# One fp32r pass for the last key, and the output product ahead of the scores, in the layer 1 attention of a perceiver kernel on one Trainium2 core

## The chip, the core and the metric

The kernel is one launch on one core of one Trainium2 chip. The metric is the device time of that launch in microseconds (us), median of several runs; lower is better.

## The reference, cut to what matters

A batch of 32 sequences of 32 positions, width 512, goes through two layers; 257 context rows per sequence are the keys. The change lies in the cross and self attention of layer 1:

```python
# cross attention of layer 1: x (32, 32, 512), ctx (32, 257, 512)
qkm = jnp.einsum('bqd,bkd->bqk', _layernorm(x), ctx) * 512 ** -0.5
x = x + jax.nn.softmax(jnp.einsum('bqk,bkd->bqd', qkm, ctx), axis=-1)   # over d, the features
# self attention of layer 1: 2 query heads, one key and one value head, of 128
q, k, v = rope(n @ Wq.T), rope(n @ Wk.T), n @ Wv.T                    # n = _layernorm(x)
x = x + (softmax(causal(q @ k.T * 128 ** -0.5)) @ v) @ Wo.T
# mixture of experts of layer 1: the router reads _layernorm(x) @ router_w.T
```

There is no softmax between the two products of the cross attention, so the 257th key enters as one more term of a sum.

## The kernel before, in words

`build` runs five stages one after the other on the five engines: cross attention, self attention and mixture of layer 0, then `phase_layer1` (cross and self attention of layer 1 and the router's logits) and the mixture of layer 1. Between stages all engines meet at a barrier. The 1024 rows are T = 8 tiles of 128 rows (four sequences each, NB = 4).

`phase_layer1` is a software pipeline written out by hand. Each engine has a loop over periods j from -1 to 10, and in period j it does the cross attention of tile j, the projections and scores of tile j - 1, the rest of the self attention of tile j - 2, and the router's logits of tile j - 3. Each engine executes its own list strictly in order; semaphores (`made` and `free`, one pair for each of eight PSUM banks, and some named ones) tie the lists together. The tables `BANK` and `ORDER` say which product uses which bank in which order.

TensorE (PE) does in a full period, in this order: `scores(j)` (line 2007), `x_T(1, j-1)` (L1972 from l_xn), `exps_T(j-2)` (L1972 from l_sm), `scores_T(j)` (two transposes of `ls`, L2015, then one of `lsl`, L2017), `x_T(0, j+1)`, `qkv(j-1)` (L1986 and L1989), `rows_T(j-3)`, `sums(j-2)` (L2059), `linear(j)` (the last key's product, L2024, and the other 256 keys, L2029), `heads_T(j-2)` (from l_o), `rotated_T(j-1)` (from l_r), `logits(j-3)` (L1978), `head_scores(j-1)` (L2047) and `out(j-2)` (L1986 with wol and woh, L1989 with ol).

Products with weights are split: high and low halves in fp32r, a format that takes one pass where f32 takes several. `split_product` does the passes with the rows' high half first (L1986), waits until VectorE (DVE) has made the low half, and does the passes with that (L1989). For `out` the high half `oh` is made by ScalarE (ACT, L1907), the low half `ol` by DVE in `low_o` (L1805).

The 257th key is treated apart. The four sequences of a tile have different last rows, so DVE's `last_score(t)` (L1810) spreads column 256 of the scores over 32 columns with a mask (`lsl`), PE transposes that, ACT copies it (L1915), and one f32 product of 32 rows with `ctxl`, the 32 last context rows, opens the accumulation of `linear`.

DVE's list in a full period: `add_output(j-3)` (L1854) with the layernorm statistics of its result (L1783, L1785, L1787), `last_score(j)`, `low_x(j-1)` (L1801), `normed(2, j-3)` (rows for the router, L1791), `norm0(j+2)`, `rotate(j-1)` (L1827 to L1834), `heads(j-2)` (L1849), `feature_softmax(j)` (L1815 to L1819, and statistics), `low_o(j-2)`, `logits(j-3)` (L1859), `softmax(j-1)` (L1838, L1842), `normed(1, j)` (L1791). GpSimd (POOL) computes each inverse root (L1764), and ahead of that, in period 0, the low halves of the weights (L1771). `ContextInputs.load` (lines 1648 to 1654) prefetches the weights and the first keys on the SP queue while the mixture of layer 0 runs.

Of the kernel before, what the change touches and what calls it, by code (L numbers as in the profile page):

```python
# [27 lines left out]
P = 128  # L28
# [1600 lines left out]
class ContextInputs:  # L1629
# [3 lines left out]
    def __init__(self, nc, ctx, A):  # L1633
        sb = lambda name, shape: ctx.enter_context(nc.sbuf_tensor("l1_" + name, shape, F32))
        sem = semaphores(nc, ctx, "l1in_")
        self.A = A
        self.wqkv, self.wo, self.rw = sb("wqkv", [P, K, 4 * HS]), sb("wo", [P, 2, D]), sb("rw", [P, K, E])
        self.ctxl = sb("ctxl", [B, D])
        self.ctxT = sb("ctxT", [P, 2, NB, K, SKP])
        self.weights_in = sem("weights_in")  # L1640
        self.ctxT_in = [[sem(f"ctxT_in{e}{b}") for b in range(NB)] for e in range(2)]
# [6 lines left out]
    def load(self, sp):  # L1648
        for t, a in ((self.wqkv, "wqkv1"), (self.wo, "wo1"), (self.rw, "rw1")):
            sp.dma_start(t[:], self.A[a].rearrange("(k p) n -> p k n", p=P)).then_inc(self.weights_in, 16)  # L1650
        sp.dma_start(self.ctxl[:], self.A["ctx"].rearrange("b k d -> b (k d)")[:, (SK - 1) * D:SK * D]).then_inc(self.weights_in, 16)
        for j in range(2):
            for b in range(NB):
                self.load_ctxT(sp, j, j, b)


def phase_layer1(nc, core, inputs):
# [6 lines left out]
    with ExitStack() as ctx:  # L1664
# [13 lines left out]
                                                                     ("woh", [P, 2, D]), ("wol", [P, 2, D])))  # L1678
        xn, xT0 = [sb(f"xn{n}", [P, D]) for n in range(2)], sb("xT0", [P, K, P])
        xh, xl = sb("xh", [P, K, P], F32R), sb("xl", [P, K, P], F32R)  # L1680
        ls, lsl, lT = sb("ls", [P, SK]), sb("lsl", [P, 32]), sb("lT", [P, 3, P])
        fm, fs, fi, ex = sb("fm", [P, 1]), sb("fs", [P, 1]), sb("fi", [P, 1]), sb("ex", [P, D])
        t1, t2, r = sb("t1", [P, W3]), sb("t2", [P, W3]), sb("r", [P, W3])
        v = [sb(f"v{n}", [P, HS]) for n in range(2)]
# [6 lines left out]
        R = ctx.enter_context(nc.psum_tensor("l1_R", [P, 8, 512], F32))  # L1691

        weights_in = inputs.weights_in
        WEIGHTS = 16 * 4
        ctxT_in, ctxn_in = [sem(f"ctxT_in{t}") for t in range(T)], [sem(f"ctxn_in{t}") for t in range(T)]
        mhalf_set, rows_stored = sem("mhalf_set"), sem("rows_stored")
        var_ready, rstd_ready, xn_ready = ([sem(f"{a}{n}") for n in range(3)] for a in ("var_ready", "rstd_ready", "xn_ready"))
# [1 line left out]
        lsl_ready, fmax, fexp, r_made, shifted, exp_done = (  # L1699
            sem(a) for a in ("lsl_ready", "fmax", "fexp", "r_made", "shifted", "exp_done"))  # L1700
        lshift, lexp = sem("lshift"), sem("lexp")
        w_high, w_low, xh_ready, oh_ready = (sem(a) for a in ("w_high", "w_low", "xh_ready", "oh_ready"))


        BANK = {"LS": 0, "XT1": 1, "PTT": 2, "LT": 3, "XT0": 4, "QKV": 6, "ROWST": 5, "PV": 2, "LO": 7, "OT": 1,
                "RT": 3, "LG": 5, "SC": 4, "WO": 6}
        ORDER = (("LS", 0), ("XT1", 1), ("PTT", 2), ("LT", 0), ("XT0", -1), ("QKV", 1), ("ROWST", 3), ("PV", 2), ("LO", 0),
                 ("OT", 2), ("RT", 1), ("LG", 3), ("SC", 1), ("WO", 2))
        PERIODS = range(-1, T + 3)
        place, counts = {}, [0] * 8  # L1710
        for j in PERIODS:
            for name, lag in ORDER:
                if 0 <= j - lag < T:
                    counts[BANK[name]] += 1
                    place[name, j - lag] = (BANK[name], counts[BANK[name]])
# [10 lines left out]
        def is_tile(t):  # L1726
            return 0 <= t < T
# [29 lines left out]
        @block.gpsimd  # L1757
        def _(pool):
            pool.memset(mhalf[:], -0.5).then_inc(mhalf_set, 1)
            pool.wait_ge(mhalf_set, 1)  # L1760

            def rsqrt(n, t):
                pool.wait_ge(var_ready[n], t + 1)
                pool.tensor_tensor(rstd[n][:], veps[n][:], mhalf[:], ALU.pow).then_inc(rstd_ready[n], 1)  # L1764

            rsqrt(0, 0)
            for j in PERIODS:
                if j == 0:
                    for i, (low, raw, high) in enumerate(((wqkvl, wqkv, wqkvh), (wol, wo, woh))):
                        pool.wait_ge(w_high, i + 1)  # L1770
                        pool.tensor_tensor(low[:], raw[:], high[:].bitcast(F32), ALU.subtract).then_inc(w_low, 1)  # L1771
                if is_tile(j - 3):
                    rsqrt(2, j - 3)
                if is_tile(j + 2):
                    rsqrt(0, j + 2)
                if is_tile(j):
                    rsqrt(1, j)

        @block.vector
        def _(dve):  # L1780
# [26 lines left out]

            def last_score(t):
                wait_read(dve, "LS", t)
                dve.tensor_scalar(lsl[:], tab("eye_tile").rearrange("p (t n) -> p t n", n=32)[:, t, :], ls[:, SK - 1:SK], None, ALU.mult)\  # L1810
                   .then_inc(lsl_ready, 1)

            def feature_softmax(t):
                wait_made(dve, "LO", t)
# [47 lines left out]
            for j in PERIODS:  # L1862
                if is_tile(j - 3):
                    add_output(j - 3)
                if is_tile(j):
                    last_score(j)
                if is_tile(j - 1):
                    low_x(j - 1)
                if is_tile(j - 3):
                    normed(2, j - 3, core.rows[:, j - 3, :])  # L1870
                if is_tile(j + 2):
                    norm0(j + 2)
                if is_tile(j - 1):
                    rotate(j - 1)
                if is_tile(j - 2):
                    heads(j - 2)
                if is_tile(j):
                    feature_softmax(j)
                if is_tile(j - 2):
                    low_o(j - 2)  # L1880
                if is_tile(j - 3):
                    logits(j - 3)
                if is_tile(j - 1):
                    softmax(j - 1)
                if is_tile(j):
                    normed(1, j, xn[1][:])
# [13 lines left out]
        def _(act):  # L1900
# [11 lines left out]

            def scores_T(t):
                wait_made(act, "LT", t)
                act.activation(lT[0:32, 2, :], bank("LT", t)[0:32, 2 * P:3 * P], ACT.Copy)  # L1915
                act.activation(flat(lT[:, 0:2, :]), bank("LT", t)[:, 0:2 * P], ACT.Copy).then_inc(free[place["LT", t][0]], 1)

            def feature_exp(t):
                act.wait_ge(fmax, t + 1)
# [11 lines left out]
            for j in PERIODS:  # L1931
                if is_tile(j):
                    scores(j)
                if is_tile(j - 1):
                    high("XT1", j - 1, flat(xh[:]), D, xh_ready)
                if is_tile(j - 2):
                    copy("PTT", j - 2, flat(pT[:]), 2 * P)
                if is_tile(j):
                    scores_T(j)
                if is_tile(j + 1):  # L1940
                    copy("XT0", j + 1, flat(xT0[:]), D)
                if j == -1:
                    act.wait_ge(weights_in, WEIGHTS)
                    act.activation(flat(wqkvh[:]), flat(wqkv[:]), ACT.Copy).then_inc(w_high, 1)
                    act.activation(flat(woh[:]), flat(wo[:]), ACT.Copy).then_inc(w_high, 1)
                if is_tile(j - 3):
                    copy("ROWST", j - 3, flat(rowsT[:]), D)
                if is_tile(j):
                    feature_exp(j)
                if is_tile(j - 2):  # L1950
                    high("OT", j - 2, flat(oh[:]), 2 * P, oh_ready)
                if is_tile(j - 1):
                    copy("RT", j - 1, flat(rT[:]), W3)
                    exps(j - 1)
# [4 lines left out]
        def _(pe):  # L1959
# [51 lines left out]
            def scores_T(t):  # L2011
                open_bank("LT", t)
                wait_read(pe, "LS", t)
                for k in range(2):
                    pe.transpose(bank("LT", t)[:, P * k:P * k + P], ls[:, P * k:P * k + P], tab("ident"))  # L2015
                pe.wait_ge(lsl_ready, t + 1)
                done("LT", t, pe.transpose(bank("LT", t)[0:32, 2 * P:3 * P], lsl[:], tab("ident")))  # L2017

            def linear(t):
                open_bank("LO", t)  # L2020
                wait_read(pe, "LT", t)
                if t == 0:
                    pe.wait_ge(weights_in, WEIGHTS)
                pe.matmul(bank("LO", t), lT[0:32, 2, :], ctxl[:], start=True, stop=True, skip_group_check=True)  # L2024
                pe.wait_ge(ctxn_in[t], 16 * NB)
                for k in range(2):
                    for b in range(NB):
                        rows = slice(S * b, S * b + S)
                        op = pe.matmul(bank("LO", t)[rows, :], lT[:, k, rows], ctxn[t % FAR_N][:, b, k, :], start=False, stop=(k == 1),  # L2029
                                       skip_group_check=True)  # L2030
                done("LO", t, op)
# [48 lines left out]
            for j in PERIODS:  # L2080
# [9 lines left out]
                    x_T(0, j + 1)  # L2090
                if is_tile(j - 1):
                    qkv(j - 1)
                if is_tile(j - 3):
                    rows_T(j - 3)
                if is_tile(j - 2):
                    sums(j - 2)
# [1 line left out]
                    linear(j)  # L2098
                if is_tile(j - 2):
                    heads_T(j - 2)  # L2100
                if is_tile(j - 1):
                    rotated_T(j - 1)
                if is_tile(j - 3):
                    logits(j - 3)
                if is_tile(j - 1):
                    head_scores(j - 1)
                if is_tile(j - 2):
                    out(j - 2)


def build(nc, A, out, stop=5):
# [73 lines left out]
```

## Time and profile before

| | |
|---|---|
| median of 3 runs | 1885.5 us (1882.01 to 1887.22) |
| the profiled execution | 1888.42 us |
| its span | 1886.6 us |
| mean granted TensorE clock | 0.946 of full speed |
| PE busy over the span | 92% |
| DVE, ACT, POOL busy | 51%, 34%, 28% |

A row of the timeline gives the start in us from the start of the span, the duration in us, the engine, the line of the kernel, the operation, what it writes and reads, and in brackets how long the engine had been idle and which instruction released it. Consecutive instructions of one kind are merged ("x32"), and the duration is then that of the group. Matmuls overlap in the pipeline, so the distance from start to start says more of their cost than the duration. The granted clock of 1.00 is 2.4 GHz, 0.50 is 1.2 GHz.

### The profile page before, as it was taken

The page shows a single profiled execution, that of the slowest core. Times are in us where ns is not written, and L with a number is a line of the kernel's source. Part 1 is how long each engine was busy: PE and PEld are TensorE (multiplying, and loading weights), DVE is VectorE, ACT ScalarE, POOL GpSimd, SP SyncE. Part 2 cuts the span into 40 slices and gives each one's busy share as a digit, 9 for nine tenths or more (in the row PEclk, how much of TensorE's full clock was granted, in tenths as well). Part 3 has the DMA queues.
Part 4 walks back from the last instruction along what each step waited for, and adds up shares of the span by engine and source line. Part 5 has one row for each costly group of instructions (what it writes and reads, how often), then busy time and mean ns, then how long its engine had stood idle before and what let it go on. Part 6 is the DMA issues. An engine that isn't in the chain of part 4 may idle for free. (4 is left out here: it accounts for less than half of the span.)

```text
span 1886.6 us, 39015 instructions
## 1 busy us (share of the span) xinstructions
PE 1739.7 (92%) x15084; PEld 1356.7 (72%) x15085; DVE 955.5 (51%) x1534; ACT 641.3 (34%) x1342; POOL 519.6 (28%) x400
## 2 busy tenths in 40 slices
PE   6999999999977999589999977985999999999996
PEld 5777777777755878478888843654888888888885
DVE  2444444444435776447457215756353774738800
ACT  2333333333323111135555423322333333333332
POOL 1111111111102110036555522101343443434432
PEclk9999999999987999689999978985999999999998
DMA  7311111111003000257567629605443673646512
GB/s 252 95 46 34 45 33 33 45 45 45 0 2 127 9 20 15 71 165 196 143 163 196 200 65 399 241 22 182 121 120 105 198 197 100 194 122 194 161 23 61
DMA packets 113771, 211.50 MB, mean 112 GB/s; under 512 B 8872, under 2 KB 29992, under 8 KB 113648
## 3 DMA queue, kind: packets, MB, share of 16 engines
q1 hardware_dynamic: 103376, 186.08, 30.4%
q0 software_dynamic: 10304, 24.12, 7.3%
q8 instruction: 68, 1.11, 0.2%
q14 instruction: 23, 0.19, 0.0%
HBM read 188.87 MB, written 23.40 MB: 113 GB/s over the span
## 5 line engine op out<-in xcount | busy, mean ns | idle before, releaser
L1475 POOL TENSOR_TENSOR x_hl<-rows,x_hh 128x512 fp32r<-128x512 f32 x138 | 192.2, 1392 | 264.3 <-ACT x_hh L1518 263.5
L1611 PE MATMUL x_YP<-x_w2l,x_hh 128*128 128x512 f32 x552 | 228.8, 414 | 1.7 <-DVE x_w2l L1423 0.9
L1581 PE MATMUL x_HP<-x_w1l,x_xh 128*128 128x512 f32 x552 | 222.4, 403 | 1.6 <-ACT x_xh L1493 1.6
L1582 PE MATMUL x_HP<-x_w1h,x_xh 128*128 128x512 f32 x552 | 218.2, 395 | 0.0
L1612 PE MATMUL x_YP<-x_w2h,x_hh 128*128 128x512 f32 x552 | 216.8, 393 | 0.0
L1421 DVE CAST x_w1h<-x_stage 128x1024 fp32r<-128x1024 f32 x88 | 98.8, 1123 | 224.7 <-PE x_HP L1586 221.7
L1503 ACT ACTIVATE rows<-x_HP 128x512 f32<-128x512 f32 x138 | 82.8, 600 | 373.3 <-PE x_HP L1586 372.5
L298 POOL TENSOR_TENSOR c_ctxl<-c_raw,c_ctxh 128x1024 fp32r<-128x1024 f32 x30 | 71.2, 2376 | 386.0 <-ACT c_ctxh L454 386.0
L1586 PE MATMUL x_HP<-x_w1h,x_xl 128*128 128x512 f32 x552 | 149.4, 393 | 0.0
L1615 PE MATMUL x_YP<-x_w2h,x_hl 128*128 128x512 f32 x552 | 148.5, 391 | 0.0
L476 ACT ACTIVATE c_sm<-c_sm,c_nmax 128x257 f32<-128x257 f32 x128 | 64.1, 503 | 207.4 <-DVE c_nmax L405 207.4
L1423 DVE TENSOR_TENSOR x_w1l<-x_stage,x_w1h 128x1024 fp32r<-128x1024 f32 x96 | 127.7, 1336 | 6.6
L1423 DVE TENSOR_TENSOR x_w2l<-x_stage,x_w2h 128x1024 fp32r<-128x1024 f32 x96 | 126.1, 1313 | 7.2
L1421 DVE CAST x_w2h<-x_stage 128x1024 fp32r<-128x1024 f32 x96 | 109.9, 1145 | 37.5 <-PE x_YP L1615 36.6
L1462 POOL TENSOR_TENSOR x_xl<-rows,x_xh 128x512 fp32r<-128x512 f32 x46 | 69.5, 1511 | 198.1 <-ACT x_xh L1493 188.6
L1581 PEld LDWEIGHTS x_HP<-x_w1l,x_xh 128*128 128x128 f32 x552 | 105.1, 190 | 23.1 <-DVE x_w1l L1423 2.4
L1586 PEld LDWEIGHTS x_HP<-x_w1h,x_xl 128*128 128x128 f32 x552 | 105.0, 190 | 22.7
L1615 PEld LDWEIGHTS x_YP<-x_w2h,x_hl 128*128 128x128 f32 x552 | 103.6, 188 | 23.4
L1582 PEld LDWEIGHTS x_HP<-x_w1h,x_xh 128*128 128x128 f32 x552 | 105.4, 191 | 20.9
L103 PE MATMUL c_KV<-c_ctxl,c_wkh 128*128 128x512 f32 x256 | 108.0, 422 | 12.9 <-DVE c_ctxl L362 12.9
L1611 PEld LDWEIGHTS x_YP<-x_w2l,x_hh 128*128 128x128 f32 x552 | 104.0, 188 | 20.5 <-DVE x_w2l L1423 1.2
L1612 PEld LDWEIGHTS x_YP<-x_w2h,x_hh 128*128 128x128 f32 x552 | 104.1, 189 | 18.4
(340 smaller groups left out, 3291.2 us busy)
## 6 DMA issues: line engine op xcount, KB each, us to landing
x_stage<-in_w SPq DMA_DIRECT2D x192, 512.0 KB, 4.3
l_ctxT<-in_ctxT SPq DMA_DIRECT2D x32, 516.0 KB, 11.3
c_raw<-in_ctxT SPq DMA_DIRECT2D x32, 512.0 KB, 4.1
l_ctxn<-in_ctx SPq DMA_DIRECT2D x32, 512.0 KB, 9.0
c_maskt<-in_mask SPq DMA_DIRECT2D x8, 514.0 KB, 4.6
rows_out<-rows SPq DMA_DIRECT2D x16, 256.0 KB, 2.0
sums<-x SPq DMA_DIRECT2D x2, 2048.0 KB, 12.9
x<-in_x SPq DMA_DIRECT2D x1, 2048.0 KB, 13.5
```

What stands on the lines that cost most here:

```text
L103: pe.matmul(out, x_high, w_low, start=first, stop=False)
L298: pool.tensor_tensor(ctxl[:, slot, :, e, :], raw[:, r], ctxh[:, slot, :, e, :].bitcast(F32), ALU.subtract).then_inc(ctx_split, 1)
L1421: dve.tensor_copy(high, stage[:, q % RING])
L1423: dve.tensor_tensor(low, stage[:, q % RING], high.bitcast(F32), ALU.subtract).then_inc(split, 1)
L1475: pool.tensor_tensor(hl[:, 4 * c:4 * c + 4, :].rearrange("p k n -> p (k n)"), g[c % 2], hh[:, 4 * c:4 * c + 4, :].rearrange("p k n -> p (k ...
L1503: act.activation(h[c % 2], HP[:, c % 2, :], ACT.Copy).then_inc(h_copied, 1)
L1581: pe.matmul(HP[:, c % 2, :], xh[:, k, :], w1l[:, k, cols], start=(k == 0), stop=False)
L1582: pe.matmul(HP[:, c % 2, :], xh[:, k, :], w1h[:, k, cols], start=False, stop=False)
L1586: op = pe.matmul(HP[:, c % 2, :], xl[:, k, :], w1h[:, k, cols], start=False, stop=(k == K - 1))
L1611: pe.matmul(YP[:, 0, :], hh[:, k, :], w2l[:, k, :], start=(k == 0), stop=False)
L1612: pe.matmul(YP[:, 0, :], hh[:, k, :], w2h[:, k, :], start=False, stop=False)
L1615: op = pe.matmul(YP[:, 0, :], hl[:, k, :], w2h[:, k, :], start=False, stop=(k == NF - 1))
```

## The change

Three edits, all in the layer 1 stage.

1. PE runs `out(j-2)` ahead of `head_scores(j-1)`.
2. The last key: DVE splits the column of scores into a high part, the rest, and the high part again, spreads all three with the mask over 96 columns; `ctxl` is loaded three times into 96 partitions, and ACT and POOL make of it high, high and low rows once. The product is then one fp32r pass of 96 rows (high times high, rest times high, high times low).
3. In period T + 1 = 9, PE, ACT and DVE do the router's transposes, copy and normalised rows of tile 6 after the heads of tile 7, not before.

```diff
@@ ContextInputs
-        self.ctxl = sb("ctxl", [B, D])
+        self.ctxl = sb("ctxl", [3 * B, D])
-        sp.dma_start(self.ctxl[:], ...).then_inc(self.weights_in, 16)
+        for i in range(3):
+            sp.dma_start(self.ctxl[B * i:B * i + B, :], ...).then_inc(self.weights_in, 16)
@@ tables of the order
-                 ("OT", 2), ("RT", 1), ("LG", 3), ("SC", 1), ("WO", 2))
+                 ("OT", 2), ("RT", 1), ("LG", 3), ("WO", 2), ("SC", 1))
+        LAST_ORDERS = {T + 1: (("PTT", 2), ("PV", 2), ("OT", 2), ("ROWST", 3), ("LG", 3), ("WO", 2))}
@@ gpsimd, j == 0
+                    pool.drain()
+                    pool.wait_ge(w_high, 1)
+                    pool.tensor_tensor(ctxl3[2 * B:, :], ctxl[2 * B:, :], ctxl3[2 * B:, :].bitcast(F32), ALU.subtract).then_inc(last_split, 1)
+                    pool.drain()
                     for i, (low, raw, high) in enumerate(((wqkvl, wqkv, wqkvh), (wol, wo, woh))):
-                        pool.wait_ge(w_high, i + 1)
+                        pool.wait_ge(w_high, i + 2)
@@ vector, last_score
-                dve.tensor_scalar(lsl[:], tab("eye_tile")...[:, t, :], ls[:, SK - 1:SK], None, ALU.mult).then_inc(lsl_ready, 1)
+                dve.tensor_copy(last_high[:], ls[:, SK - 1:SK])
+                dve.drain()
+                for i in (0, 2):
+                    dve.tensor_copy(last_parts[:, i:i + 1], last_high[:].bitcast(F32))
+                dve.tensor_tensor(last_parts[:, 1:2], ls[:, SK - 1:SK], last_high[:].bitcast(F32), ALU.subtract)
+                dve.drain()
+                dve.tensor_tensor(lsl[:].rearrange("p (i n) -> p i n", i=3),
+                                  tab("eye_tile")...[:, t:t + 1, :].to_broadcast([P, 3, B]),
+                                  last_parts[:].unsqueeze(2).to_broadcast([P, 3, B]), ALU.mult).then_inc(lsl_ready, 1)
@@ vector, list of a period
-                if is_tile(j - 3):
+                if is_tile(j - 3) and j != T + 1:
                     normed(2, j - 3, core.rows[:, j - 3, :])
...
                     heads(j - 2)
+                if j == T + 1:
+                    normed(2, j - 3, core.rows[:, j - 3, :])
@@ scalar
-                act.activation(lT[0:32, 2, :], bank("LT", t)[0:32, 2 * P:3 * P], ACT.Copy)
+                act.activation(lastT[:], bank("LT", t)[0:3 * B, 2 * P:3 * P], ACT.Copy)
...
                     act.wait_ge(weights_in, WEIGHTS)
+                    act.activation(ctxl3[:], ctxl[:], ACT.Copy).then_inc(w_high, 1)
@@ tensor, linear and list of a period
-                    pe.wait_ge(weights_in, WEIGHTS)
-                pe.matmul(bank("LO", t), lT[0:32, 2, :], ctxl[:], start=True, stop=True, skip_group_check=True)
+                    pe.wait_ge(last_split, 1)
+                pe.matmul(bank("LO", t), lastT[:], ctxl3[:], start=True, stop=True, skip_group_check=True)
...
-                if is_tile(j - 3):
+                if is_tile(j - 3) and j != T + 1:
                     rows_T(j - 3)
...
                     heads_T(j - 2)
+                if j == T + 1:
+                    rows_T(j - 3)
...
                     logits(j - 3)
+                if is_tile(j - 2):
+                    out(j - 2)
                 if is_tile(j - 1):
                     head_scores(j - 1)
-                if is_tile(j - 2):
-                    out(j - 2)
```

ACT's copy of the rows' transposes is moved in period 9 in the same way.

## Rows read from the trace of the kernel before

**Rows 1.** Busy time by stretch: span, busy us (and instructions) by engine, then clock, DMA share, GB/s
```profile
1162.67:1178.00 15.33, 12.89 (x95) 7.68 (x94) 10.46 (x28) 4.55 (x14) 1.65 (x3) 1.00 1.04 402
...
1209.20:1225.10 15.90, 14.79 (x110) 9.91 (x109) 11.68 (x31) 5.84 (x18) 1.65 (x3) 0.91 0.31 112
...
1268.66:1279.70 11.04, 7.56 (x27) 5.75 (x26) 3.38 (x10) 1.37 (x3) 0.55 (x1) 0.50 0.07 24
```

**Rows 2.** Waits of PE and its weight loads, 1130 to 1300 us: total, times, longest
```profile
PE l_R L2047 <- ACT l_rT L1903: 9.3, 7, 1.9
...
PEld l_R L1989 <- DVE l_ol L1805: 2.3, 5, 0.5
```

**Rows 3.** Timeline of PE, end of two periods and one whole period
```profile
1186.15 1.92 PE L2029 MATMUL l_R<-l_ctxn,l_lT 128*32 128x512 f32 x16
...
1202.37 1.92 PE L2029 MATMUL l_R<-l_ctxn,l_lT 128*32 128x512 f32 x16
...
1206.89 0.68 PE L2047 MATMUL l_R<-l_rT 128*128 128x128 f32 x4 [1.10 <-ACT l_rT L1903]
...
1208.56 0.73 PE L1989 MATMUL l_R<-l_woh,l_ol 128*128 128x512 f32 x2
1209.22 1.96 PE L2007 MATMUL l_R<-l_ctxT,l_xT 128*32 128x257 f32 x32
...
1212.04 0.27 PE L2017 MATMUL l_R<-table,l_lsl 128*32 128x128 f32 x1
...
1214.41 1.07 PE L1989 MATMUL l_R<-l_wqkvh,l_xl 128*128 128x512 f32 x4
1215.32 0.60 PE L1972 MATMUL l_R<-table,rows 128*128 128x128 f32 x4
...
1216.30 1.12 PE L2024 MATMUL l_R<-l_ctxl,l_lT 32*128 32x512 f32 x2
1217.35 1.92 PE L2029 MATMUL l_R<-l_ctxn,l_lT 128*32 128x512 f32 x16
```

**Rows 4.** Timeline of DVE, the same period
```profile
1208.09 0.41 DVE L1805 TENSOR_TENSOR l_ol<-l_R,l_oh 128x256 fp32r<-128x256 f32 x1
...
1208.49 0.41 DVE L1838 SCALAR_TENSOR_TENSOR l_sm<-l_R,table 128x256 f32<-128x256 f32 x1
...
1211.33 0.18 DVE L1785 BATCH_NORM_AGGREGATE l_mv<-l_stats 128x2 f32<-128x6 f32 x1
1211.59 0.15 DVE L1787 TENSOR_SCALAR l_veps<-l_mv 128x1 f32<-128x1 f32 x1
1211.66 0.24 DVE L1810 TENSOR_SCALAR l_lsl<-table,l_ls 128x32 f32<-128x32 f32 x1
```

**Rows 5.** Timeline of ACT, the same period
```profile
1205.98 0.38 ACT L1907 ACTIVATE l_oh<-l_R 128x256 fp32r<-128x256 f32 x1
```

**Rows 6.** Timeline of all engines, start of the stage
```profile
1135.87 4.51 POOL L1771 TENSOR_TENSOR l_wqkvl<-l_wqkv,l_wqkvh 128x2048 fp32r<-128x2048 f32 x1 [1.78 <-ACT l_wqkvh L1944]
...
1137.93 2.49 DVE L1810 TENSOR_SCALAR l_lsl<-table,l_ls 128x32 f32<-128x32 f32 x1 [3.19 <-ACT l_ls L1911]
...
1140.34 2.35 POOL L1771 TENSOR_TENSOR l_wol<-l_wo,l_woh 128x1024 fp32r<-128x1024 f32 x1
...
1141.65 2.07 PE L2024 MATMUL l_R<-l_ctxl,l_lT 32*128 32x512 f32 x2
```

**Rows 7.** Issue of the load of ctxl: ns min/median/max, when
```profile
L1651 SPq DMA_DIRECT2D l_ctxl<-in_ctx x1: 569/569/569, 1043.7 to 1043.7; - x1
```

**Rows 8.** Timeline of PE, end of the stage
```profile
1257.51 0.66 PE L1972 MATMUL l_R<-table,l_xn 128*128 128x128 f32 x4 [0.63 <-DVE l_xn L1791]
...
1265.88 0.68 PE L2047 MATMUL l_R<-l_rT 128*128 128x128 f32 x4
...
1268.66 0.63 PE L1972 MATMUL l_R<-table,l_sm 128*128 128x128 f32 x2
...
1272.13 1.12 PE L1972 MATMUL l_R<-table,rows 128*128 128x128 f32 x4 [2.84 <-DVE rows L1791]
```

More of the change, by code:

```diff
@@ L1650, in load @@
             sp.dma_start(t[:], self.A[a].rearrange("(k p) n -> p k n", p=P)).then_inc(self.weights_in, 16)
-        sp.dma_start(self.ctxl[:], self.A["ctx"].rearrange("b k d -> b (k d)")[:, (SK - 1) * D:SK * D]).then_inc(self.weights_in, 16)
+        for i in range(3):
+            sp.dma_start(self.ctxl[B * i:B * i + B, :], self.A["ctx"].rearrange("b k d -> b (k d)")[:, (SK - 1) * D:SK * D])\
+              .then_inc(self.weights_in, 16)
         for j in range(2):
@@ L1680, in phase_layer1 @@
         xh, xl = sb("xh", [P, K, P], F32R), sb("xl", [P, K, P], F32R)
-        ls, lsl, lT = sb("ls", [P, SK]), sb("lsl", [P, 32]), sb("lT", [P, 3, P])
+        ls, lT = sb("ls", [P, SK]), sb("lT", [P, 2, P])
+        last_high, last_parts, lsl = sb("last_high", [P, 1], F32R), sb("last_parts", [P, 3]), sb("lsl", [P, 3 * B])
+        lastT, ctxl3 = sb("lastT", [3 * B, P], F32R), sb("ctxl3", [3 * B, D], F32R)
         fm, fs, fi, ex = sb("fm", [P, 1]), sb("fs", [P, 1]), sb("fi", [P, 1]), sb("ex", [P, D])
@@ L1693, in phase_layer1 @@
         weights_in = inputs.weights_in
-        WEIGHTS = 16 * 4
+        WEIGHTS = 16 * 6
         ctxT_in, ctxn_in = [sem(f"ctxT_in{t}") for t in range(T)], [sem(f"ctxn_in{t}") for t in range(T)]
@@ L1701, in phase_layer1 @@
         lshift, lexp = sem("lshift"), sem("lexp")
-        w_high, w_low, xh_ready, oh_ready = (sem(a) for a in ("w_high", "w_low", "xh_ready", "oh_ready"))
+        w_high, w_low, xh_ready, oh_ready, last_split = (sem(a) for a in ("w_high", "w_low", "xh_ready", "oh_ready", "last_split"))
         BANK = {"LS": 0, "XT1": 1, "PTT": 2, "LT": 3, "XT0": 4, "QKV": 6, "ROWST": 5, "PV": 2, "LO": 7, "OT": 1,
@@ L1711, in phase_layer1 @@
         for j in PERIODS:
-            for name, lag in ORDER:
+            for name, lag in LAST_ORDERS.get(j, ORDER):
                 if 0 <= j - lag < T:
@@ L1809, in last_score @@
                 wait_read(dve, "LS", t)
-                dve.tensor_scalar(lsl[:], tab("eye_tile").rearrange("p (t n) -> p t n", n=32)[:, t, :], ls[:, SK - 1:SK], None, ALU.mult)\
-                   .then_inc(lsl_ready, 1)
+                dve.tensor_copy(last_high[:], ls[:, SK - 1:SK])
[5 more added lines that the diff above has]
+                dve.tensor_tensor(lsl[:].rearrange("p (i n) -> p i n", i=3),
+                                  tab("eye_tile").rearrange("p (t n) -> p t n", n=B)[:, t:t + 1, :].to_broadcast([P, 3, B]),
+                                  last_parts[:].unsqueeze(2).to_broadcast([P, 3, B]), ALU.mult).then_inc(lsl_ready, 1)
             def feature_softmax(t):
@@ L1914, in scores_T @@
                 wait_made(act, "LT", t)
-                act.activation(lT[0:32, 2, :], bank("LT", t)[0:32, 2 * P:3 * P], ACT.Copy)
-                act.activation(flat(lT[:, 0:2, :]), bank("LT", t)[:, 0:2 * P], ACT.Copy).then_inc(free[place["LT", t][0]], 1)
+                act.activation(lastT[:], bank("LT", t)[0:3 * B, 2 * P:3 * P], ACT.Copy)
+                act.activation(flat(lT[:]), bank("LT", t)[:, 0:2 * P], ACT.Copy).then_inc(free[place["LT", t][0]], 1)
             def feature_exp(t):
@@ L1951, in _ @@
                     high("OT", j - 2, flat(oh[:]), 2 * P, oh_ready)
+                if j == T + 1:
+                    copy("ROWST", j - 3, flat(rowsT[:]), D)
                 if is_tile(j - 1):
@@ L2016, in scores_T @@
                 pe.wait_ge(lsl_ready, t + 1)
-                done("LT", t, pe.transpose(bank("LT", t)[0:32, 2 * P:3 * P], lsl[:], tab("ident")))
+                done("LT", t, pe.transpose(bank("LT", t)[0:3 * B, 2 * P:3 * P], lsl[:], tab("ident")))
             def linear(t):
@@ L2092, in _ @@
                     qkv(j - 1)
-                if is_tile(j - 3):
+                if is_tile(j - 3) and j != T + 1:
                     rows_T(j - 3)
@@ L2100, in _ @@
                     heads_T(j - 2)
+                if j == T + 1:
+                    rows_T(j - 3)
                 if is_tile(j - 1):
```

## The prediction

> **What bounds the kernel now.** I read the busy time by stretch first, to find what the stage is short of; then the waits of PE; then the timeline of each engine over one period; then the start and the end of the stage. The stage takes about 155 of 1887 us. In a late period PE is busy 14.79 of 15.90 us and DVE 11.68 us [rows 1]: PE looks like the bound, and its visible loss is the wait for the rotated heads in front of `head_scores`, 9.3 us in seven waits [rows 2]. That is what edit 1 aims at. But a second wait is there, on `ol`, 2.3 us in five [rows 2], and the timeline shows what it means. Take as L the end of `linear`, 1202.37 + 1.92 = 1204.29 [rows 3]. Behind L, DVE does the feature softmax and its statistics, and only then `low_o`, from 1208.09 to 1208.50 [rows 4]. PE starts the low passes of `out` at 1208.56 [rows 3], at once. So the end of `out` is set by DVE, not by when PE began it: `head_scores` at 1206.89 fills a hole. The same DVE list then runs without a break through `softmax` (1208.49), `add_output` and its statistics into `last_score` at 1211.66, whose result is ready at 1211.90; PE transposes it at 1212.04 [rows 3, 4]. DVE has 0.1 us to spare there. The loop `linear`, `low_o`, `out`, `scores`, `lsl`, `qkv`, `linear` is closed through both engines.
>
> An undisturbed period is 14.98 us: 1204.29 to 1219.27. The one before it, 1188.07 to 1204.29, took 16.22 [rows 3]; it holds a stretch at 1.2 GHz. I count three such among the five full periods, at about 1.2 us each.
>
> **The order of WO and SC, full periods.** I move the rows of one period. PE can start the high passes of `out` when ACT has `oh`, at 1206.36 [rows 5], instead of waiting for the heads until 1206.89; it does them, and waits for `ol` until 1208.56 as before. Then the low passes; `head_scores` now begins where `scores` began, 1209.22. Its results come 0.68 later, at 1209.90 (it ran 0.68 [rows 3]). DVE stands at `softmax` from 1208.49 and starts it at 1209.94: 1.45 us late, and so is all that is queued behind it: the shifted maxima, xn, `add_output`, its statistics, `last_score`. That one starts at 1213.11 instead of 1211.66. `scores` itself is 0.44 later, which the DVE queue covers (`ls` would be ready some 0.9 us ahead of DVE).
>
> **The longer last_score.** Now five operations and two drains. A 128x1 operation takes 0.15, the next after a drain starts 0.08 later (1211.33 + 0.18 to 1211.59), undrained ones follow closer (1211.59 to 1211.66), the spreading one is at least the old 0.24 [rows 4]: 0.15 + 0.08 + three narrow ones 0.33 + 0.08 + 0.26 is about 0.90, against 0.24. Bounds 0.5 and 1.2. I take +0.65. It lies on the path: PE has 0.09 of slack. So PE transposes `lsl` 1.45 + 0.65 - 0.09 = 2.01 us later and `qkv` and `linear` follow.
>
> **The one pass.** The last key takes 1216.30 to 1217.35, 1.05 us; an fp32r pass of 512 columns takes (1215.32 - 1214.41) / 4 = 0.23 [rows 3]. Gain 0.82 in each of eight tiles. The bounds are 0 (if 96 rows or the format cost what f32 does) and 0.82; other fp32r products stand beside it, so 0.82. A weight load of 96 columns for the transpose of `lsl`, ACT's copy with 96 partitions and the same free size: nothing, hidden behind `qkv`.
>
> Net per full period: 2.01 - 0.82 = +1.19, and the period becomes 16.17. It applies to the five steps into periods 3 to 7: **+5.95**. DVE then has 0.4 us left before L, so it does not add more.
>
> Periods 1 and 2 have no `out` ahead of `head_scores` in the period before them. Into 1 the longer last_score is hidden by ACT's `xh`: -0.82. Into 2 it shows with 0.6: -0.23. Together **-1.05**.
>
> **The clock.** Before, three stretches at 1.2 GHz cost 3.6 us. In the new order part of such a stretch falls into PE's waits for `ol` and `lsl`; what stays is the low passes and `head_scores`, 0.66 + 0.44 at double, some 0.85. How many there will be the rows cannot say: none in the stretch with 12.89 of 15.33 us busy, clock 1.00, and a clock of 0.91 in one with more work [rows 1]. I take half of five, 2.1 us: **-1.5**. Ends -3.6 and +2.4.
>
> **The start.** DVE's first `last_score`, 0.24 us elsewhere, took 2.49 us and ended at 1140.42, as POOL's big subtraction ended at 1140.38 [rows 6]. DVE was held while POOL worked. Now ACT's copy of ctxl3, about 0.5 (a 128x256 copy is 0.38 [rows 5]), comes ahead of the weights' copy, POOL's big subtraction ends at about 1140.9, and its next one, 2.35 long, follows at once. The first of DVE's operations gets through between them; the ones after the drain are then held until about 1143.25, and `lsl` is ready at 1143.9 instead of 1140.42: +3.45. The last key's pass is at 1.2 GHz there, 2.0 us [rows 6] to about 0.43: -1.57. Sum **+1.9**. If nothing is held, `lsl` is ready at 1138.85: -3.1. I take the first, because the only row of DVE beside this subtraction shows a full hold. The Trainium skill, SBUF — State Buffer, section "Who interferes with whom", says that DVE and GpSimd take their shared ports by an exclusive lock, and that a DVE operation with two SBUF inputs also contends with a GpSimd one that reads SBUF. By that rule the subtraction and the spreading product, both new in this place, are held as well, and the start is the +1.9; by the row alone any value between the ends would do.
>
> POOL's new small subtraction lies in its wait for the weights (1.78 us idle [rows 6]). The two extra loads of 64 KB are issued near 1043.7 [rows 7] at 0.57 us each or less, 90 us ahead of their use: nothing, unless the SP queue delays a load of the mixture's weights behind them.
>
> **The end.** Period 8 starts when xn of tile 7 is there; PE already waited 0.63 us for it at 1257.51 [rows 8], and it comes 1.45 later. In period 8 `head_scores` of tile 7 at 1265.88 goes behind `out` of tile 6, which took until 1268.66 less a little: SC is made at 1268.9 instead of 1266.56, and `exps_T` of tile 7 moves from 1268.66 to 1271.0: +2.34. Edit 3 then gives back: PE no longer stands 2.84 us in front of the rows' transposes at 1272.13 [rows 8] but goes on to `sums`; the transposes come behind the heads, and the logits must now wait for ACT's copy. Counted through at the clock of 0.50, the stretch from `exps_T` to the end of `out`, 11.04 us [rows 1], becomes 9.7: -1.34 (the old wait of 2.84 goes, ACT's copies of 0.4 and 0.7 come onto the path). Sum **+2.45**. Without edit 1 this end would be 1.3 us faster.
>
> **Sum.** 5.95 - 1.05 - 1.5 + 1.9 + 2.45 = +7.75 us on the profiled execution's 1888.4, that is 1896.2. That execution was 2.9 us above the median of the runs, so the median goes to 1885.5 + 7.75, 1893 us. About 0.3%, 5.7 us, is what a measurement of this kernel can tell from no change.
>
> **Rivals.**
> *The PE sum holds (faster).* If `ol` were ready when PE has done the high passes, the wait of 1.10 would go in five periods, 0.82 in eight, and 1.3 at the end: -5.5 - 6.6 - 1.3 + 1.9 = -11.5, 1874 us. For it: PE 93% busy in a period. Against: `low_o` ends at 1208.50, 4.2 us behind L, whatever PE does. It decides from where `low_o` ends before 1207.4. If DVE only recovers the 1.45, about 1882. Chance 0.17.
> *The small terms cancel (no change).* The hold at the start does not happen (-5.0 on my sum), or the slow stretches of PE vanish (-2.1), with the loop as I say: 1888 to 1891. Chance 0.29.
> *The clock falls oftener.* PE gets new holes, 1.1 us before the low passes and 1.5 us before `lsl`. If every full period has a slow stretch at the old 1.2 us, +3.9: 1897; if the level also stays low longer at the start, 1900. The Trainium skill, TensorE: Matmul & The Clock Gate, section "HAM oscillation", has this as a rule: groups of matmuls with waits between them fall back to the low clock. Here waits of 2.4 us in a period left the clock at 1.00 [rows 1], so it gets 0.10. The case that the 96-row pass costs as much as f32, +6.6, is in it.
> *The forecast*, 1893, 0.44.
>
> The range 1877 to 1899 holds all but the far end of the first rival and of the third. Slower than 1891.2: 0.54; faster than 1879.8: 0.17; between: 0.29.
>
> **What would show it.** Right: in a full period the timeline of DVE has an idle gap of 1.4 us before L1838, released by L2047; PE waits about 1.5 us for `lsl`; the one L2024 takes 0.23; DVE's first spreading product ends with POOL's second subtraction; `exps_T` of tile 7 comes 3.8 us later behind the end of tile 7's `linear`. Wrong: no such gap, `out` ending before 1208.5 in the shifted period, or periods of 14 us or less between ends of `linear`.

## The result, and the profile after

The changed kernel took 1897.66 us (median of 4 runs, 1896.87 to 1898.21) against 1885.22 beside it: ratio 1.0064, 95% interval 1.0048 to 1.008, 12.4 us slower. Forecast: 1893, range 1877 to 1899. The profiled execution took 1897.86 us, its span is 1896.1, its mean clock 0.941.

The stage of layer 1 grew from 160.5 us (the prediction said about 155) to 173.2 us (from the first to the next stage's first POOL instruction). The busy time by stretch, one full period [rows 1 before]:

```profile
1208.00:1225.00 17.00, 14.86 (x107) 9.95 (x106) 11.61 (x34) 5.32 (x15) 1.64 (x3) 0.90 0.53 171
```

PE does about as much in 17 us as before in 15.9. The waits of PE in the stage, which answer to [rows 2]:

```profile
PE l_R L2039 <- DVE l_lsl L1826: 8.5, 6, 5.3
PE l_R L2011 <- DVE l_ol L1815: 5.7, 6, 1.0
PE l_R L2008 <- ACT l_oh L1926: 4.5, 6, 1.3
...
PE l_R L2069 <- ACT l_rT L1922: 1.8, 1, 1.8
```

The wait for rT is gone but for one; three others stand in its place. Of the 8.5 us for `lsl`, 5.3 are one wait at the start of the stage. PE in one period (L2011 low passes of `out`, L2069 `head_scores`, L2029 `scores`, L2039 the spread column, L2046 and L2051 `linear`), to be held against [rows 3]:

```profile
1189.00 1.92 PE L2051 MATMUL l_R<-l_ctxn,l_lT 128*32 128x512 f32 x16
...
1193.04 0.50 PE L2008 MATMUL l_R<-l_wol,l_oh 128*128 128x512 f32 x1 [0.63 <-ACT l_oh L1926]
...
1195.19 1.22 PE L2011 MATMUL l_R<-l_woh,l_ol 128*128 128x512 f32 x2 [0.94 <-DVE l_ol L1815]
1196.21 1.05 PE L2069 MATMUL l_R<-l_rT 128*128 128x128 f32 x4
1197.19 2.53 PE L2029 MATMUL l_R<-l_ctxT,l_xT 128*32 128x257 f32 x32
...
1201.37 0.31 PE L2039 MATMUL l_R<-table,l_lsl 128*96 128x128 f32 x1 [0.61 <-DVE l_lsl L1826]
...
1205.16 0.61 PE L2081 MATMUL l_R<-l_v,l_pT 128*128 128x128 f32 x4
1205.52 0.48 PE L2046 MATMUL l_R<-l_ctxl,l_lastT 96*128 96x512 f32 x1
1205.93 1.92 PE L2051 MATMUL l_R<-l_ctxn,l_lT 128*32 128x512 f32 x16
```

`linear` ends at 1190.92; the low passes of `out` begin 4.27 us behind it, as before. They and `head_scores` run at 1.2 GHz (1.02 and 0.98 from start to start, against 0.66 and 0.44 in the period of [rows 3]). The period is 16.93. DVE in the same period [rows 4]:

```profile
1194.72 0.41 DVE L1815 TENSOR_TENSOR l_ol<-l_R,l_oh 128x256 fp32r<-128x256 f32 x1
...
1197.30 0.42 DVE L1855 SCALAR_TENSOR_TENSOR l_sm<-l_R,table 128x256 f32<-128x256 f32 x1 [2.09 <-PE l_R L2069]
...
1200.48 0.14 DVE L1820 CAST l_last_high<-l_ls 128x1 fp32r<-128x1 f32 x1
...
1201.05 0.26 DVE L1826 TENSOR_TENSOR l_lsl<-table,l_last_parts 128x96 f32<-128x96 f32 x1
```

DVE stands 2.09 us for `head_scores`. The new `last_score` takes 0.83, from 1200.48 to 1201.31. The start [rows 6]:

```profile
1134.02 4.50 POOL L1781 TENSOR_TENSOR l_wqkvl<-l_wqkv,l_wqkvh 128x2048 fp32r<-128x2048 f32 x1 [0.51 <-ACT l_wqkvh L1964]
...
1135.43 0.22 DVE L1823 COPY l_last_parts<-l_last_high 128x1 f32<-128x1 f32 x2
1135.56 2.99 DVE L1824 TENSOR_TENSOR l_last_parts<-l_ls,l_last_high 128x1 f32<-128x1 f32 x1
1138.48 2.34 POOL L1781 TENSOR_TENSOR l_wol<-l_wo,l_woh 128x1024 fp32r<-128x1024 f32 x1
1138.62 2.32 DVE L1826 TENSOR_TENSOR l_lsl<-table,l_last_parts 128x96 f32<-128x96 f32 x1
```

Both DVE operations with two inputs in SBUF end within 0.15 us of the end of a subtraction of POOL. And the end [rows 8]:

```profile
1256.58 1.92 PE L2051 MATMUL l_R<-l_ctxn,l_lT 128*32 128x512 f32 x16
...
1265.92 1.12 PE L1994 MATMUL l_R<-table,l_xn 128*128 128x128 f32 x4 [1.48 <-DVE l_xn L1801]
...
1279.91 0.44 PE L1994 MATMUL l_R<-table,l_sm 128*128 128x128 f32 x2 [1.96 <-ACTq L1947]
...
1288.55 1.05 PE L2011 MATMUL l_R<-l_woh,l_ol 128*128 128x512 f32 x2
```

`exps_T` of tile 7 starts 21.41 us behind the end of the last `linear` (1258.50), before it was 16.79; from there to the end of `out` it is 9.69 us instead of 10.98.

### The profile page after: what moved, and what is told of

It is laid out like the page before. It is cut to its first block and busy times, and to the rows that moved or that the text cites. A ratio compares the mean times of both kernels' runs of the same rounds, so it can differ in the third digit from the quotient of the medians.

```text
span 1896.1 us, 39053 instructions
## 1 busy us (share of the span) xinstructions
PE 1741.2 (92%) x15076; PEld 1362.3 (72%) x15077; DVE 960.9 (51%) x1566; ACT 642.7 (34%) x1343; POOL 519.0 (27%) x401
```

## The experiments

Theory A: DVE's list carries the loss, since `head_scores` now waits for low passes that wait for `low_o`. Theory B: the loss comes from the held start and a clock that falls there. Periods below are from end to end of `linear`, into tiles 3 to 7; before 15.00, 16.22, 14.98, 16.20, 16.40; after 16.94, 16.93, 16.95, 17.18, 16.52.

**e1: edit 1 undone.** The order table and PE's list as before, edits 2 and 3 kept.

```diff
-                if is_tile(j - 2):
-                    out(j - 2)
                 if is_tile(j - 1):
                     head_scores(j - 1)
+                if is_tile(j - 2):
+                    out(j - 2)
```

> The changed kernel with head_scores back ahead of out (edit 1 undone); one pass and the moved router's work stay. Theory A (DVE's list carries the loss: SC comes only behind the low passes of out, which wait for DVE's ol): the full period falls from 16.94 to about 14.7 us (14.98 + 0.56 for the longer last_score - 0.82 for the pass), up to 15.9 where PE is at 1.2 GHz; the end gains some 3.8; total 1883 to 1888 us, ratio to before 0.998 to 1.001. Theory B (the loss comes from the held start and the clock that has fallen there, the order costs nothing): full period stays above 16, total above 1893.

1884.07 us, ratio 0.9983 (0.9971 to 0.9995). Periods 16.01, 16.04, 14.77, 15.97, 14.31. The whole loss went with one edit. The held start stayed: DVE's first subtraction of the split took 2.89 us here too. B falls.

**e2: edit 1 alone**, on the kernel before.

> The kernel before with only edit 1, out ahead of head_scores. Theory A: full period 14.98 + 1.36 = 16.3 us, and 16.9 if the low passes and head_scores run at 1.2 GHz; five of them +5 to +6, and the end +3.8 (xn of tile 7 later by 1.46, exps_T of tile 7 by 2.34): 1894 to 1897 us. DVE idle ahead of L1838 by 1.4 us or more in each full period. Theory B: no loss without the other edits, 1885 or a few us less, since the wait of 9.3 us for rT is gone.

1897.43 us, 1.0057 (1.0036 to 1.0077). Periods 16.22, 16.29, 17.10, 17.10, 17.06. Its timeline of DVE shows the wait in a period at the clock of 1.00:

```profile
1193.76 0.41 DVE L1805 TENSOR_TENSOR l_ol<-l_R,l_oh 128x256 fp32r<-128x256 f32 x1
...
1195.44 0.42 DVE L1838 SCALAR_TENSOR_TENSOR l_sm<-l_R,table 128x256 f32<-128x256 f32 x1 [1.20 <-PE l_R L2047]
...
1198.70 0.23 DVE L1810 TENSOR_SCALAR l_lsl<-table,l_ls 128x32 f32<-128x32 f32 x1
```

16.25 undisturbed against the 16.3 worked out, 17.1 with a slow stretch. The wait of DVE is 1.20 us, where at least 1.4 was expected. The order alone makes the loss.

**e3: edit 2 alone** (the pass, with its loads, split and spreading).

> The kernel before with only edit 2, the one fp32r pass of 96 rows. Theory A: start +1.5, each period -0.82 for the pass and +0.56 for lsl where it shows: five full periods -1.3, periods 1 and 2 -1.0 to +1.8 depending on the clock; total -1 to +2, 1884 to 1887 us. Theory B: most of the 12.4 us is here, 1892 or more.

1884.72 us, 0.9997 (0.9984 to 1.001): no difference. Periods 14.75, 15.96, 16.18, 15.03, 15.55: PE wins 0.8 for the last key and waits 0.36 to 0.66 for `lsl`.

**e4: edit 3 alone.**

> The kernel before with only edit 3, the router's rows of tile 6 behind the heads of tile 7. Both theories: PE's wait of 2.84 us ahead of the rows' transposes goes, the copies by ACT come onto the path, -1.3 us: 1884 us, within the noise; the stretch from exps_T of tile 7 to the end of its out 9.7 us instead of 11.0.

1884.69 us, 0.9992 (0.9982 to 1.0002), too small to be told from none. From `exps_T` to the end of `out` it took 8.79 us, not the 9.7 expected; part of it ran at 2.4 GHz (mean granted clock 0.68, against 0.50 in the kernel before).

**e5: ol early**, on the changed kernel.

```diff
@@ scalar
+                if is_tile(j - 2):
+                    high("OT", j - 2, flat(oh[:]), 2 * P, oh_ready)
                 if is_tile(j):
                     feature_exp(j)
-                if is_tile(j - 2):
-                    high("OT", j - 2, flat(oh[:]), 2 * P, oh_ready)
@@ vector, feature_softmax, behind the maximum
+                if is_tile(t - 2):
+                    low_o(t - 2)
                 dve.wait_ge(fexp, t + 1)
@@ vector, list of a period
                 if is_tile(j):
                     feature_softmax(j)
-                if is_tile(j - 2):
+                elif is_tile(j - 2):
                     low_o(j - 2)
```

> The changed kernel, with ol made early: ACT makes oh ahead of the feature exponential, DVE makes ol while ACT works on it. Theory A (the place of low_o in DVE's list is what turned edit 1 into a loss): PE no longer waits 0.94 us for ol, head_scores moves up to about 3 us behind the end of linear, DVE no longer stands 2 us ahead of L1838, full period 14.4 us, the same or a little above where PE is at 1.2 GHz; total 1878 to 1884 us. If only the swap as such cost time (a bank, the order of PE), the period stays near 16.9 and the total near 1897.

1881.41 us, 0.9979 (0.997 to 0.9988). Periods 14.36, 14.39, 14.42, 14.70, 13.98. PE and then DVE:

```profile
1189.63 0.62 PE L2013 MATMUL l_R<-l_woh,l_ol 128*128 128x512 f32 x2
1190.09 0.61 PE L2071 MATMUL l_R<-l_rT 128*128 128x128 f32 x4
...
1195.19 0.32 PE L2041 MATMUL l_R<-table,l_lsl 128*96 128x128 f32 x1 [1.17 <-DVE l_lsl L1826]
```

```profile
1188.09 0.42 DVE L1815 TENSOR_TENSOR l_ol<-l_R,l_oh 128x256 fp32r<-128x256 f32 x1
...
1191.14 0.41 DVE L1857 SCALAR_TENSOR_TENSOR l_sm<-l_R,table 128x256 f32<-128x256 f32 x1
```

Moving one DVE operation of 0.42 us, and ACT's `oh` that it needs, into the 0.9 us in which DVE waited for the exponential turns the same order from a loss of 0.6% into a gain of 0.2%. PE's wait for `ol` and DVE's for `head_scores` are gone; in this period PE waits only for `lsl`. The five periods took 71.9 us against 84.5. The clock was 1.00 in all five and 0.90 in all five of the changed kernel, so by the 0.90 us each worked out below some 4.5 us of that difference is the clock's. Whether the clock stayed up because the waits were gone is not shown.

**e6: last_score ahead of the statistics** of `add_output`, `low_o` late.

> The changed kernel, with last_score ahead of the statistics of add_output in DVE's list (the rest as changed, low_o late). Theory A says that the second half of the loop runs over DVE into lsl: lsl comes about 0.9 us earlier behind SC, PE's wait of 0.6 us for it goes, full period 16.94 down to about 16.3 us; total 1892 to 1895. If PE's own order or the clock alone sets the period, nothing changes (1897).

1895.54 us, 1.0049 (1.0036 to 1.0063), just above the 1892 to 1895 expected and not told apart from the changed kernel by the intervals. Periods 15.19, 16.01, 17.51, 17.84, 16.39. The wait for `lsl` shrank from 8.5 to 7.7 us, 5.1 of it at the start (0.37 to 0.67 were left in four of the full periods, where it was expected to go), but `heads` came later: PE waited 5.2 us for l_o instead of 2.3. What DVE gave at one place it took at another.

**e7: POOL's large subtractions later.**

```diff
@@ gpsimd, j == 0
+                    rsqrt(0, 2)
+                    pool.wait_ge(xn_ready[0], 3)
                     for i, (low, raw, high) in enumerate(...):
+                        if i == 1:
+                            rsqrt(1, 0)
...
-                if is_tile(j + 2):
+                if is_tile(j + 2) and j != 0:
                     rsqrt(0, j + 2)
-                if is_tile(j):
+                if is_tile(j) and j != 0:
                     rsqrt(1, j)
```

> The changed kernel, with POOL's two large subtractions behind the statistics and xn of tile 2 (and the second behind the inverse root of tile 0), so that none of them runs beside the first last_score. If POOL holds DVE there: no DVE operation of the first last_score over 0.3 us, lsl some 4.8 us earlier, end of the first linear 14.4 us behind the start of the stage instead of 19.2, total 1892 to 1894. If the hold has another cause: as changed, 1897.

1893.11 us, 1.0039 (1.0025 to 1.0053). No DVE operation of the first `last_score` took more than 0.26 us. The first `linear` ends 12.2 us behind the start of the stage instead of 19.2, 2.2 us earlier than expected; the next period took 16.5 instead of 14.2 and gave part back. With no subtraction of POOL beside them, DVE's operations are not held.

**e8: e5, e6 and e7 together.**

> All three together on the changed kernel: ol early, last_score ahead of the statistics, POOL's large subtractions late. Full period 13.3 to 13.8 us, then DVE is the bound (12.2 us of work and the waits for ACT and POOL); first linear 4 us earlier; total 1869 to 1876 us, ratio to before 0.991 to 0.995. If the clock takes back what the order gives: 1880 or more.

1877.52 us, 0.9958 (0.9944 to 0.9972). The total is above the 1869 to 1876 expected. Periods 13.55, 14.54, 14.51, 14.79, 13.21, all at the clock of 1.00: the first and the last as expected or shorter, the three in the middle longer. In those three PE waited 0.93 or 0.94 us for l_o, which DVE makes, and 0.37 to 0.67 for `lsl`; in the other two it did not wait for l_o. At the start POOL's second subtraction held DVE in a new place, as it did in e7 (timeline of all engines):

```profile
1146.09 2.34 POOL L1785 TENSOR_TENSOR l_wol<-l_wo,l_woh 128x1024 fp32r<-128x1024 f32 x1
1146.15 2.55 DVE L1805 TENSOR_SCALAR l_xn<-x,l_mv,l_rstd 128x512 f32<-128x512 f32 x1 [0.66 <-POOL l_rstd L1770]
```

**e9: e8, and that subtraction behind this xn** (`pool.wait_ge(xn_ready[1], 1)` ahead of it).

> As e8, with POOL's second large subtraction also behind xn of tile 0 in the cross attention's second norm. In e8 that subtraction started 0.06 us ahead of DVE's xn and held it for 2 us, on the path. If the hold is what that row shows, the period into tile 1 goes from 17.96 to about 16 us and the total to 1875 to 1876 us; if the start of the period is set by something else (ACT, the load of the keys), 1877.5 as e8.

1879.0 us, 0.9962 (0.995 to 0.9974): no gain over e8. The period into tile 1 was 17.00 instead of 17.96, where 16 was expected, and the total missed. That xn took 0.55 us, but the hold moved on to DVE's next operation with two inputs in SBUF, the subtraction of tile 1's `last_score`, and PE then waited for `lsl`:

```profile
1149.12 2.35 POOL L1786 TENSOR_TENSOR l_wol<-l_wo,l_woh 128x1024 fp32r<-128x1024 f32 x1 [0.66 <-DVE l_xn L1806]
...
1149.31 2.17 DVE L1829 TENSOR_TENSOR l_last_parts<-l_ls,l_last_high 128x1 f32<-128x1 f32 x1
...
1151.88 0.45 PE L2047 MATMUL l_R<-table,l_lsl 128*96 128x128 f32 x1 [1.23 <-DVE l_lsl L1831]
```

That wait of 1.23 us is about what the period lacks to the 16 expected. A run with the subtraction moved past this place too was not made.

**e10: e9 with edit 1 undone.**

> As e9, with edit 1 undone: head_scores ahead of out again, with ol made early. Theory A: SC then waits for ACT's rT, about 0.7 us of PE's time in a full period, but SC comes earlier for DVE; DVE is near its bound, so the period changes by -0.3 to +0.7 us: 1874 to 1880 us. If edit 1 pays once ol is early, e9 is ahead of this one by 1 to 4 us.

1882.98 us, 0.9978 (0.9966 to 0.999), above the 1874 to 1880 of theory A and 4.0 us behind e9. PE waits 7.2 us for rT again. Edit 1 seems to pay once `ol` is early, but the intervals of e9 and e10 overlap, and in the profiled executions two of the five periods of e10 had a clock of 0.90 and none of e9's.

**e11: e9 with edit 2 undone**, the last key in f32 from 32 rows, and so without POOL's small subtraction.

> As e9, with edit 2 undone: the last key in f32 from 32 rows, last_score one operation. DVE is the fuller engine now (11.5 of 14.5 us in e8), PE has some room: 0.65 less on DVE's list against 0.82 more on PE's. If the loop runs over DVE, the period stays or falls by up to 0.4 us and the total is 1873 to 1878; if PE is the bound, +0.8 per tile and 1881 to 1884.

1874.44 us, 0.9938 (0.9925 to 0.9951), the fastest, 11.9 us under the kernel before beside it. Periods 13.74, 13.96, 13.91, 13.92, 13.70, and its busy time by stretch:

```profile
1198.00:1212.00 14.00, 13.77 (x114) 9.19 (x106) 11.26 (x31) 5.15 (x15) 1.64 (x3) 1.00 0.74 257
```

PE has next to no hole left. Against e9 (periods 13.55, 14.53, 14.54, 14.80, 13.22) the three in the middle are 0.6 to 0.9 us shorter, though PE has more work and DVE less: the waits for l_o, 0.95 us in each of them, are gone, so DVE had carried these three. The first is 0.2 and the last 0.5 longer, so the mean falls by only 0.3 us. The stage is 4.8 us shorter than in e9, and only 1.4 of it lies in these five periods: the time up to the end of `linear` of tile 2 fell from 43.6 to 42.0 us, and what follows the last `linear` from 39.6 to 37.9. What shortened those two was not tried.

## Why the prediction was right, and where it missed

The direction, the range and the main mechanism were right, and the clock was not. The measured 1897.66 is 4.7 us above the forecast and 1.3 below the upper end of the range. It is the time of the rival *The clock falls oftener* (1897), which had a chance of 0.10, and that rival's condition, a slow stretch in every full period, is what the profiled execution shows. That the time still lay in the range is partly luck, as the count of slow stretches was missed.

*The order of WO and SC.* Right, and the main thing. The low passes start 4.27 us behind `linear` whoever is ahead; the undisturbed period of the order alone is 16.25 (worked out 16.34), and `last_score` starts 1.37 us later behind `linear` than before (worked out 1.45). Taking edit 1 out removes the loss (e1), edit 1 alone makes it (e2), and making `ol` early turns it round (e5). Two signs had the wrong size. PE's wait for `lsl` was 0.61 us where about 1.5 was named; `scores` ahead of it ran partly at 1.2 GHz (2.53 us instead of 1.96), which filled 0.57 of the gap. DVE's wait was 1.20 us in e2 at the full clock and 2.09 here, where 1.4 was named.

*The longer last_score and the one pass.* `last_score` took 0.83 us for 0.90. From the start of `sums` to that of the product with 256 keys PE took 1205.93 - 1205.16 = 0.77 us; in the kernel before it was 1217.35 - 1215.76 = 1.59, by this row:

```profile
1215.76 0.61 PE L2059 MATMUL l_R<-l_v,l_pT 128*128 128x128 f32 x4
```

That is the 0.82 of the sum. The pass itself did not get down to 0.23: from its start to the next it took 0.41 us instead of 1.05, a gain of 0.64. The other 0.18 came from `sums` ahead of it, 0.36 instead of 0.54; why is not shown. So the total of this term was right, and part of it was luck.

*The clock.* This step failed, in its count. I took half of five stretches at 0.85 us and so -1.5. A stretch cost 0.90 us, but there were five: each period had a mean clock of 0.90, with the low passes and `head_scores` at 1.2 GHz, which adds 0.36 + 0.54 = 0.90 us. That makes some 4.5 for the five instead of the old 3.6, so +0.9. Without them the period of 16.93 is 16.03, where 16.17 was worked out. The five took 84.5 us against 78.8: +5.7, where 5.95 - 1.5 = 4.45 was forecast. The miss of 2.4 on the clock was partly made up by periods 0.14 shorter (0.7) and by the last one, 0.4 shorter than the others. What sets the count stays open. e2 has the same waits of PE for `oh` and `ol` and had three slow periods of five, as had the kernel before, e1 and e3; e6 had three, e4, e7 and e10 two, and e5, e8, e9 and e11 none. Each of these is one execution, so it is not shown that the new waits brought the clock down.

*Periods 1 and 2.* Forecast -1.05, measured 27.5 against 25.8 us. That difference is hardly the change's: e4, whose first periods are those of the kernel before, took 28.2 at a clock of 0.88. The profiled execution of before had a clock of 1.00 there; the sum was made against an execution that was fast in this place. Against e4 the two periods are 0.6 us shorter.

*The start.* +1.5 for +1.9, by the mechanism forecast. Which operations were held differs: the cast and the copies of one column were not, the subtraction was held to the end of POOL's first subtraction and the spreading product to the end of the second, both with two inputs in SBUF. `lsl` was ready 2.9 us later than before, where 3.45 was forecast. The trace agrees here with the Trainium skill, SBUF — State Buffer, section "Who interferes with whom": a DVE instruction with two inputs in SBUF contends with a GpSimd instruction that reads SBUF.

*The end.* +3.3 for +2.45. `exps_T` came 4.6 us later, not 3.8, and behind it the stretch to the end of `out` took 9.69 us for 9.7. That agreement does not show edit 3 at work: e2, which has edit 1 and not edit 3, took 9.64 us for the same stretch, since the later `exps_T` had already shortened PE's wait for the rows from 2.84 to 1.70 us. With the old order edit 3 alone went from 10.98 to 8.79, at a higher clock. The forecast took its gain of 1.34 against rows of the old order, and was right in the number only.

The sum over the stage is +12.7 for a forecast of +7.75: 1.5 + 1.8 + 5.7 + 3.3, and 0.4 behind the end of `out`, which the forecast did not have. *The PE sum holds* fell for this kernel, and its condition, `ol` ready early, is what e5 made true.

## What to carry to other kernels

When an in-order engine waits ahead of A, filling the hole with B helps only if B's own last input is there: look up when each input of B is made before A and B change places. If another engine's list is queued behind A, A's lateness is paid on that list as well. Where two engines are nearly full, count the work that an edit moves onto the second one.

## What the runs showed that I had not expected

Two periods of the stage, unchanged in order and work, took 25.8 us in the execution of the kernel before and 28.2 in that of e4, with a granted clock of 1.00 in the one and 0.88 in the other; a sum against a single execution carries that. A DVE subtraction of 128x1, 0.15 us elsewhere, took 2.99 us beside a POOL subtraction, while a 128x1 cast (0.15) and two copies (0.22 together) just ahead, beside the same POOL subtraction, were not held. Moving the POOL work away from one DVE operation made it hold the next one (e8, then e9): both places have to be looked at before it is moved.
